# Attention on one core: bursts of two, three, three with a score and a maximum in each pair, statistics in two places, four PSUM banks for maxima and three for scores and items

## The chip, the core and the metric

The kernel runs on one core of a Trainium2 chip. Five engines work side by side and wait for each other through semaphores: TensorE (PE; its weight loads have rows of their own, PEld), VectorE (DVE), ScalarE (ACT), GpSimd (POOL) and SyncE (SP), which issues the DMA transfers. The metric is the time of the whole program on the device, in microseconds; lower is better.

## What is computed

A layer with cross attention, self attention, a GELU layer and a mixture of eight experts, for 8 batches of 512 tokens of width 256. The change lies in the attention, which is run twice for each batch (once against a context, once against itself), with 16 heads of 16:

```python
def _mha(x, ctx, mask, qw, qb, kw, kb, vw, vb):
    q = _split_heads(x @ qw + qb)
    k = _split_heads(ctx @ kw + kb)
    v = _split_heads(ctx @ vw + vb)
    scores = jnp.einsum('bqhd,bkhd->bhqk', q, k) / np.sqrt(D // H).astype(np.float32)
    ...
    probs = jax.nn.softmax(scores, axis=-1)
    out = jnp.einsum('bhqk,bkhd->bqhd', probs, v)
    return out.reshape(x.shape[0], x.shape[1], D)
...
ca = _mha(input_tensor, ctx_tensor, ctx_attn_mask, ...)
x = _self_output(ca, input_tensor, co_w, co_b, co_g, co_be)
sa = _mha(x, x, None, ...)
x = _self_output(sa, x, so_w, so_b, so_g, so_be)
```

`_self_output` is a product with a 256 x 256 matrix, a residual and a layer norm.

## The kernel before

The work is written out by hand, engine by engine; each engine runs its list in order. The attention phase has 16 **units** (8 batches, cross and self). A unit has 64 scores and 64 maxima. A **score** (`score`, L993) is a matmul of keys by queries for one head and 128 keys, 128 x 512 in one PSUM bank; ScalarE takes its exponential into SBUF (L739). A **maximum** (`maximum`, L982) is the same product turned, queries by keys; VectorE reduces it to the negative row maximum (L798). These maxima of a head go back, through POOL (L531, L533) and two DMAs in `keep_maxima` and `load_maxima` (L420, L431), as two more rows of the stacked queries, so that the score comes out with the maximum taken off. Maxima therefore run 34 places (`LEAD`) ahead of scores, into the next unit. Both kinds use only one half of the array's rows (52 or 50 of 128): which half is the head's last bit, so two matmuls in different halves can run side by side.

A unit is cut into 8 **blocks** of 8 scores, and a block into three **bursts** (`BLOCK_OF`). TensorE's list in a block is: burst one, a **values** product (`values`, L1005: four heads' exponentials by V, of the block before), burst two, the block's two **items** (`BLOCK_ITEMS`), burst three, a values product of this block. Items are the projections of neighbouring units: `k`, `q` (12 rows of L918 for two, evicted by ScalarE, L657), `v` (L918, evicted by ScalarE, L672), `o` (L918, evicted by VectorE, L774), and transposes: `at` (L955, evicted by VectorE's reciprocal and product, L761, L763), `tb` and `in` (L910, evicted by ScalarE, L655). A sign ahead of the name says of which unit they are: `>` the next, `>>` the one after, `<` the one before.

PSUM has eight banks: four in a **ring** for scores and items (`RING_BANKS`), handed out in TensorE's order by `places`, three for maxima (`MAX_BANKS`), one for values. Before TensorE writes a bank it waits for whoever reads it. For the ring:

```python
first = n < RING_BANKS or starting <= n < starting + RING_BANKS
bank[key] = (n % RING_BANKS, None if first else order[n - RING_BANKS])
```

and for maxima, in `maximum`, `pe.wait_ge(max_made, u * 64 + m - MAX_BANKS + 1)`: the reduction three places back with three banks.

VectorE's list in a burst is its reductions, then **moments** (statistics for a layer norm, L334 to L342: of a unit's sum by `SUM_MOMENTS`, of the input two units ahead by `X_MOMENTS`, which only units with a cross unit two places on have), then in burst two the items it evicts. ScalarE's list is a burst's exponentials, in even blocks after burst one the copy of the attention output (L725), and after burst two its items. The lists of POOL and SP have fixed places of their own (`POOL_ITEMS`, `period`).

Of the kernel before, what the change touches and what calls it, by code (L numbers as in the profile page):

```python
# [36 lines left out]
CHUNKS = ((0, 4), (4, 3))  # L37
CAP = T + GR

RING_BANKS, MAX_BANKS = 4, 3  # L40
BLOCK_OF = ((0, 1, 2), (3, 4, 5), (6, 7))
BLOCKS, BURSTS = H * QT // 8, 3 * H * QT // 8
LEAD = 34
AHEAD = 4
# [6 lines left out]
MAX_ROWS, SCORE_ROWS = MASK_ROW + 2, MAX_ROW + 2  # L51
STACKED = ((0, 1, 0), (0, 0, 1))

BLOCK_ITEMS = ((">k0", ">q0"), ("<at3", ">k1"), ("<tb1", "at0"), ("<o0", "<o1"),
               (">q1", ">v0"), ("at1", ">v1"), ("tb0", ">>in0"), ("at2", ">>in1"))
X_MOMENTS = {1: (0,), 3: (1,), 4: (2,), 5: (3,), 7: (4,)}
SUM_MOMENTS = {11: (0,), 12: (1, 2), 13: (3,), 14: (4,)}
WEIGHT_LOADS = ((0, 2), (2, 4), (4, 8))
WEIGHT_ORDER = (1, 0, 2, 3, 4, 5, 6, 7)
START_ITEMS = ["in0", "in1", "k0", "q0", "k1", "q1", "v0", "v1", ">in0", ">in1"]  # L60
# [20 lines left out]
def present(name, before, after, after2):  # L81

    if name.startswith("<"):
        return bool(before)
    if name.startswith(">>"):
        if not after2:
            return False
        return after2[0] or kind_of(name) not in ("ctx", "norm")
    if name.startswith(">"):
        return bool(after)  # L90
    return True
# [8 lines left out]
def places(units):  # L100
# [3 lines left out]
    for u, now in enumerate(units):  # L104
        before = units[u - 1] if u else None
        after, after2 = (units[u + n] if u + n < len(units) else None for n in (1, 2))
        for block, items in enumerate(BLOCK_ITEMS):
            for burst, scores in enumerate(BLOCK_OF):
                order += [(8 * block + e, u) for e in scores]
# [65 lines left out]
def attention_phase(nc, ctx, A, scratch):  # L175
# [125 lines left out]

    def max_place(n):

        m = n ^ 1 if n % 8 in (4, 5) else n
        return m // 16, m // 8 % 2, m // 2 % 4, m % 2

    def spread_row(name):
# [37 lines left out]
    def sum_moments(dve, step, u):  # L345
        if step == 0:
            dve.wait_ge(sum_made, u * 2 + 2)
            if u:
                dve.wait_ge(t_aggr, u * QT)
        if step < QT:  # L350
            spread(dve, 1, sum_tok, t_stats, step)
        else:
            if u:
                dve.wait_ge(t_normed, u * QT)
            gather(dve, 1, t_stats, t_aggr, t_var, u)
# [7 lines left out]
    with nc.Block() as block:  # L363
# [284 lines left out]
        def _(act):  # L648
# [83 lines left out]
            def period(u, par, now, before, after, after2):  # L732
                for burst in range(BURSTS):
                    block, part = burst // 3, burst % 3
                    for e in (8 * block + k for k in BLOCK_OF[part]):
                        act.wait_ge(score_mm, u * 64 + e + 1)
# [6 lines left out]
                    if part == 1:  # L743
                        for name in BLOCK_ITEMS[block]:
                            if present(name, before, after, after2):
# [7 lines left out]
        def _(dve):  # L753
# [25 lines left out]
            def x_moments(step, u, b):  # L779
                if step == 0:  # L780
                    dve.wait_ge(x_in, u * 16 + 16)
                    if positive(b):
                        dve.wait_ge(x_aggr, b * QT)
                if step < QT:
                    spread(dve, 0, x_tok[:, u % KEPT], x_stats, step)
                else:
                    if positive(b):
                        dve.wait_ge(x_normed, b * QT)
                        dve.wait_ge(x_root, b)
                    gather(dve, 0, x_stats, x_aggr, x_var, b)  # L790
# [82 lines left out]
            def period(u, par, now, before, after, after2):  # L873
                for burst in range(BURSTS):
                    block, part = burst // 3, burst % 3
                    for m in (8 * block + k + LEAD for k in BLOCK_OF[part]):
                        if m < 64:
# [3 lines left out]
                    if before:  # L881
                        for step in SUM_MOMENTS.get(burst, ()):
                            sum_moments(dve, step, u - 1)
                    if after2 and after2[0]:
                        for step in X_MOMENTS.get(burst, ()):
                            x_moments(step, u + 2, after2[1])
                    if part == 1:
                        for name in BLOCK_ITEMS[block]:
                            if present(name, before, after, after2):
# [5 lines left out]
        def _(pe):  # L895
            def frees(name, u):
                if isinstance(name, int):
                    return exp_made, u * 64 + name + 1
                kind, n = kind_of(name), int(name[-1])
                return {"in": lambda: (in_up, u * KD + n + 1),  # L900
                        "tb": lambda: (tb_up, u * KD + n + 1),
                        "k": lambda: (qk_up, u * 4 + 2 * n + 1),
                        "q": lambda: (qk_up, u * 4 + 2 * n + 2),
                        "v": lambda: (v_made, u * 2 + n + 1),
                        "at": lambda: (at_norm, u * NG + n + 1),
                        "o": lambda: (sum_made, u * 2 + n + 1)}[kind]()
# [64 lines left out]
            def maximum(u, m):  # L971
                g, i, qt, half = max_place(m)
                pair = 2 * g + i
                if m % 32 == 0:
                    pe.wait_ge(k_in, 96 * (2 * u + m // 32 + 1))
                    pe.wait_ge(q_in, 96 * (2 * u + m // 32 + 1))
                    if m == 0:
                        pe.wait_ge(mask_in, 32 * u + 32)
                if positive(u * 64 + m - MAX_BANKS + 1):
                    pe.wait_ge(max_made, u * 64 + m - MAX_BANKS + 1)  # L980
                block = slice(BLOCK * half, BLOCK * half + MAX_ROWS)
                pe.matmul(ps[:, max_bank(u, m)], qst[block, u % 2, pair, qt * P:(qt + 1) * P],  # L982
                          kst[block, u % 2, pair, :],
                          start=True, stop=True).then_inc(max_mm, 1)

            def score(u, e, par):
                g, kt, i, half = e // 16, e // 4 % 4, e // 2 % 2, e % 2
                pair = 2 * g + i
                bank, before = bank_of[e, u]
                if before:  # L990
                    pe.wait_ge(*frees(*before))
                block = slice(BLOCK * half, BLOCK * half + SCORE_ROWS)
                pe.matmul(ps[:, bank], kst[block, par, pair, kt * P:(kt + 1) * P],  # L993
                          qst[block, par, pair, :], start=True, stop=True).then_inc(score_mm, 1)
# [51 lines left out]
                    item(name, u, *now)  # L1046

            def period(u, par, now, before, after, after2):
                def of_burst(scores):
                    return [(8 * block + k, 8 * block + k + LEAD) for k in scores]  # L1050

                def highest(m):
                    if m < 64:
                        maximum(u, m)
                    elif after:
                        maximum(u + 1, m - 64)

                for block in range(BLOCKS):
                    if block % 2 == 0:
                        pe.wait_ge(nm_in, 32 * (u * NG + block // 2 + 1))  # L1060
                    (e0, m0), (e1, m1), (e2, m2) = of_burst(BLOCK_OF[0])
                    score(u, e0, par)
                    score(u, e1, par)
                    highest(m0)
                    highest(m1)
                    score(u, e2, par)
                    highest(m2)
                    if block:
                        values(u, (2 * block - 1) // QT, (2 * block - 1) % QT, par)
                    elif before:  # L1070
                        values(u - 1, NG - 1, QT - 1, 1 - par)
                    (e0, m0), (e1, m1), (e2, m2) = of_burst(BLOCK_OF[1])
                    score(u, e0, par)
                    highest(m0)
                    score(u, e1, par)
                    score(u, e2, par)
                    highest(m1)
                    highest(m2)
                    for name in BLOCK_ITEMS[block]:
                        if present(name, before, after, after2):  # L1080
                            item(name.strip("<>"), *whose(name, u, now, before, after, after2))
                    (e0, m0), (e1, m1) = of_burst(BLOCK_OF[2])
                    score(u, e0, par)
                    score(u, e1, par)
                    highest(m0)
                    highest(m1)
                    values(u, 2 * block // QT, 2 * block % QT, par)

            run(pe, start, period, end)


# [1300 lines left out]
```

## Time and profile before

| | us |
|---|---|
| median of the runs shown (1821.68 to 1825.79) | 1823.74 |
| the profiled execution | 1824.35 |
| its span | 1822.6 |
| TensorE busy in the span | 1693.1 |
| VectorE | 1432.2 |
| ScalarE | 1206.0 |
| POOL | 1167.4 |

The profile is of one execution. The span runs from the first to the last instruction; the profiled time has little beside it. A TensorE that is busy is not always at its peak: the ends of matmuls are modelled, and a short wait shows in the row of a weight load (PEld), in brackets, as idle time before it and who ended it.

### The profile page before, as it was taken

How to read it: one execution, taken by the hardware profiler on the slowest of the kernel's cores; microseconds unless marked ns; L12 is line 12 of the kernel's file. 1: busy time of each engine (PE TensorE's matmuls, PEld its weight loads, DVE VectorE, ACT ScalarE, POOL GpSimd, SP SyncE). 2: the span in 40 equal slices, each digit the busy share in tenths (PEclk: the TensorE clock that was granted, in tenths of full speed). 3: DMA queues.
4: the chain of work that ended last, by engine and by line, in shares of the span. 5: the costliest groups of instructions: out<-in, count | busy, mean ns of one | idle time of the engine just before them, and what ended most of it. 6: DMA issues, size and time to landing. Idle time of an engine off the chain costs nothing. (4 is left out here: it accounts for less than half of the span.)

```text
span 1822.6 us, 35167 instructions
## 1 busy us (share of the span) xinstructions
PE 1693.1 (93%) x11784; PEld 1230.7 (68%) x11784; DVE 1432.2 (79%) x2810; ACT 1206.0 (66%) x2256; POOL 1167.4 (64%) x1062
## 2 busy tenths in 40 slices
PE   3999999999999999999979989829999999999996
PEld 2445555555555555555447888819999999999996
DVE  4889888888888888888827898876877777778874
ACT  2377777777777777777755545417777777777773
POOL 5457556675656755545457556655777778778776
PEclk8699999999999999999999999959999999999998
DMA  6656655556655546555318475646777677776772
GB/s 168 128 121 127 121 138 124 117 120 124 131 126 131 117 116 121 121 126 115 95 45 323 165 269 198 240 137 241 207 234 230 215 240 219 239 226 214 240 231 49
DMA packets 122921, 303.04 MB, mean 166 GB/s; under 512 B 24794, under 2 KB 44890, under 8 KB 122484
## 3 DMA queue, kind: packets, MB, share of 16 engines
q1 hardware_dynamic: 107860, 279.97, 53.7%
q0 software_dynamic: 13440, 17.93, 4.9%
q10 hardware_dynamic: 1440, 2.89, 0.6%
q8 instruction: 94, 1.54, 0.4%
q14 instruction: 87, 0.71, 0.1%
HBM read 198.46 MB, written 102.01 MB: 165 GB/s over the span
## 5 line engine op out<-in xcount | busy, mean ns | idle before, releaser
L798 DVE TENSOR_REDUCE nz<-ps 128x1 f32<-128x512 f32 x1024 | 637.4, 682 | 120.2 <-PE ps L982 117.8
L739 ACT ACTIVATE spare<-ps 128x512 f32<-128x512 f32 x1024 | 542.7, 603 | 136.7 <-PE ps L993 135.5
L2017 POOL TENSOR_TENSOR kq<-slices_f,kq 128x256 fp32r<-128x256 f32 x224 | 301.8, 1436 | 122.0 <-ACT kq L2075 116.0
L982 PE MATMUL ps<-kq 50*128 50x512 f32 x1024 | 306.5, 437 | 13.0 <-DMA kq<-parts_kept 10.8
L993 PE MATMUL ps<-kq 52*128 52x512 f32 x1024 | 280.4, 462 | 1.4 <-ACT spare L739 1.2
L993 PEld LDWEIGHTS ps<-kq 52*128 52x128 f32 x1024 | 113.9, 185 | 248.4 <-ACT spare L739 123.2
L1005 PE MATMUL ps<-spare,vaug 128*32 128x512 f32 x2048 | 273.8, 607 | 0.0
L982 PEld LDWEIGHTS ps<-kq 50*128 50x128 f32 x1024 | 150.3, 189 | 67.8 <-DVE nz L798 49.8
L1929 DVE TENSOR_TENSOR slices_f<-ps_f,slices_f 128x256 f32<-128x256 f32 x224 | 94.0, 420 | 120.3 <-ACT slices_f L2067 105.1
L2174 PE MATMUL ps_f<-kq 128*128 128x256 f32 x896 | 179.9, 284 | 5.9 <-DVE kq L1893 5.9
L2008 POOL DMA_INDIRECT out<-x_tok,targets x72 | 137.5, 1910 | 36.7 <-DMA out<-x_tok,targets 23.4
L2174 PEld LDWEIGHTS ps_f<-kq 128*128 128x128 f32 x896 | 145.3, 189 | 6.7 <-DVE kq L1893 6.7
L2067 ACT ACTIVATE slices_f<-ps_f 128x256 f32<-128x256 f32 x224 | 85.1, 380 | 86.3 <-PE ps_f L2174 85.6
L2174 PE MATMUL ps_f<-kq,we_hi 128*128 128x256 f32 x448 | 130.1, 291 | 7.7 <-DVE we_lo L1893 5.8
L1893 DVE TENSOR_TENSOR kq<-we_raw,kq 128x1792 fp32r<-128x1792 f32 x60 | 134.6, 2244 | 0.7
L1893 DVE TENSOR_TENSOR we_lo<-we_raw,we_hi 128x1792 fp32r<-128x1792 f32 x57 | 129.4, 2270 | 0.7 <-ACT we_hi L2054 0.3
L2174 PE MATMUL ps_f<-kq,we_lo 128*128 128x256 f32 x448 | 126.9, 283 | 0.0
L2174 PE MATMUL ps_f<-x_lo,kq 128*128 128x256 f32 x448 | 126.0, 281 | 0.0
L2174 PE MATMUL ps_f<-x_lo,we_hi 128*128 128x256 f32 x448 | 126.0, 281 | 0.0
L2075 ACT ACTIVATE kq<-slices_f 128x256 fp32r<-128x256 f32 x224 | 92.6, 414 | 38.4 <-DVE slices_f L1929 38.4
L531 POOL CAST nsplit<-nzt 128x128 fp32r<-128x128 f32 x64 | 18.6, 290 | 151.1 <-DVE nzt L808 151.1
L1583 PE MATMUL ps_f<-kq 128*128 128x512 f32 x384 | 104.8, 410 | 7.4 <-DVE kq L1380 5.4
(258 smaller groups left out, 4018.2 us busy)
## 6 DMA issues: line engine op xcount, KB each, us to landing
we_raw<-in_experts_w SPq DMA_DIRECT2D x120, 896.0 KB, 5.0
kq<-parts_kept SPq DMA_DIRECT2D x384, 128.0 KB, 4.3
xs<-zeros SPq DMA_DIRECT2D x64, 518.0 KB, 7.6
parts_kept<-parts SPq DMA_DIRECT2D x64, 512.0 KB, 3.0
x_raw<-xs SPq DMA_DIRECT2D x32, 259.0 KB, 2.8
x<-sum_tok SPq DMA_DIRECT2D x16, 512.0 KB, 2.9
x_tok<-x SPq DMA_DIRECT2D x16, 512.0 KB, 4.3
x_tok<-in_x SPq DMA_DIRECT2D x8, 512.0 KB, 4.8
```

Of the source, the lines that this page charges most:

```text
L739: act.activation(probs[:, e % 8], ps[:, bank_of[e, u][0]], ACT.Exp, scale=SCALE).then_inc(exp_made, 1)
L798: dve.tensor_reduce(nz[:, g % 2, place:place + 1], ps[:, max_bank(u, m)], AX.X, ALU.max, negate=True).then_inc(max_made, 1)
L982: pe.matmul(ps[:, max_bank(u, m)], qst[block, u % 2, pair, qt * P:(qt + 1) * P], kst[block, u % 2, pair, :], start=True, stop=True).then_i ...
L993: pe.matmul(ps[:, bank], kst[block, par, pair, kt * P:(kt + 1) * P], qst[block, par, pair, :], start=True, stop=True).then_inc(score_mm, 1)
L1005: ins = pe.matmul(ps[32 * j:32 * j + 32, OUT], vaug[:, par, kt, G * g + j], probs[:, (4 * kt + j) % 8], start=kt == 0, stop=kt == QT - 1, ...
L1583: ins = pe.matmul(out, l_, r_, start=n == 0, stop=n == len(terms) - 1)
L1893: dve.tensor_tensor(w_lo[n % 2][:, c], w_raw[:, c], w_hi[n % 2][:, c].bitcast(F32), ALU.subtract).then_inc(wlo_made, 1)
L1929: dve.tensor_tensor(u_f[:, pq % UPS], ps[:, slot_banks[q][0], GR:2 * GR], silu[:, pq % UPS], ALU.mult).then_inc(u_made, 1)
L2008: pool.indirect_dma_start(out=scratch["out"], in_=eo[:, n % 2, t], in_offset=None, out_offset=bass.IndirectOffsetOnAxis(ap=targets[:, n % ...
L2017: pool.tensor_tensor(u_lo[:, it], u_f[:, pq % UPS], u_hi[:, it].bitcast(F32), ALU.subtract).then_inc(ulo_made, 1)
L2075: act.activation(u_hi[:, it], u_f[:, pq % UPS], ACT.Copy).then_inc(uhi_made, 1)
L2174: ins = pe.matmul(ps[:, slot_banks[q][0], c * GR:(c + 1) * GR], left, right, start=m == 0, stop=m == len(terms) - 1)
```

## The change

Two constants hand one PSUM bank from the ring to the maxima: three for scores and items, four for maxima. The bursts of a block become 2, 3, 3 scores. In each burst TensorE's order is now one score, one maximum, one score, one maximum, and so on; `max_place` swaps every two maxima, so that the maximum of a pair uses the half of the array that its score does not. In three blocks (1, 5 and 7) the two items change places, so that the attention transpose `at` comes second. The moments of the input move to bursts 1 and 4 (blocks 0 and 1), those of the sum to bursts 12 and 13 (block 4). Engines' work is otherwise the same, and so are the lists of POOL and SP.

```diff
-RING_BANKS, MAX_BANKS = 4, 3
-BLOCK_OF = ((0, 1, 2), (3, 4, 5), (6, 7))
+RING_BANKS, MAX_BANKS = 3, 4
+BLOCK_OF = ((0, 1), (2, 3, 4), (5, 6, 7))
...
-BLOCK_ITEMS = ((">k0", ">q0"), ("<at3", ">k1"), ("<tb1", "at0"), ("<o0", "<o1"),
-               (">q1", ">v0"), ("at1", ">v1"), ("tb0", ">>in0"), ("at2", ">>in1"))
-X_MOMENTS = {1: (0,), 3: (1,), 4: (2,), 5: (3,), 7: (4,)}
-SUM_MOMENTS = {11: (0,), 12: (1, 2), 13: (3,), 14: (4,)}
+BLOCK_ITEMS = ((">k0", ">q0"), (">k1", "<at3"), ("<tb1", "at0"), ("<o0", "<o1"),
+               (">q1", ">v0"), (">v1", "at1"), ("tb0", ">>in0"), (">>in1", "at2"))
+X_MOMENTS = {1: (0, 1, 2, 3), 4: (4,)}
+SUM_MOMENTS = {12: (0,), 13: (1, 2, 3, 4)}
...
-        m = n ^ 1 if n % 8 in (4, 5) else n
+        m = n ^ 1
...
-                def of_burst(scores):
-                    return [(8 * block + k, 8 * block + k + LEAD) for k in scores]
+                def burst(scores):
+                    for k in scores:
+                        score(u, 8 * block + k, par)
+                        highest(8 * block + k + LEAD)
...
+                    burst(BLOCK_OF[0])
...
+                    burst(BLOCK_OF[1])
...
+                    burst(BLOCK_OF[2])
```

The order on TensorE shows what stands where, and in brackets which semaphores the instruction or the waits just ahead of it name. The semaphores are raised by ScalarE's exponential (`exp_made`), VectorE's reduction (`max_made`) and ScalarE's copy of a key or query product (`qk_up`). First, TensorE in block 0 of a unit, from burst two to the first item (`k0`), before:

```order
L993 MATMUL ps<-kq 128x512 [waits exp_made]
L982 MATMUL ps<-kq 128x512 [waits max_made]
L993 MATMUL ps<-kq 128x512 [waits exp_made] x2
L982 MATMUL ps<-kq 128x512 [waits max_made] x2
L918 MATMUL ps<-ctx_hi,w_hi 128x512 [waits ctx_lo_made,exp_made]
L918 MATMUL ps<-ctx_lo,w_hi 128x512
```

The same place now:

```order
L993 MATMUL ps<-kq 128x512 [waits exp_made]
L982 MATMUL ps<-kq 128x512 [waits max_made]
L993 MATMUL ps<-kq 128x512 [waits exp_made]
L982 MATMUL ps<-kq 128x512 [waits max_made]
L993 MATMUL ps<-kq 128x512 [waits exp_made]
L982 MATMUL ps<-kq 128x512 [waits max_made]
L918 MATMUL ps<-ctx_hi,w_hi 128x512 [waits ctx_lo_made,exp_made]
L918 MATMUL ps<-ctx_lo,w_hi 128x512
```

Scores and maxima take turns, and the exponential that the first row of L918 waits for is now that of the first score of this burst; before, it was the last score of burst one. Second, TensorE in the same block, from the end of the second item (`q0`) over burst three to the first burst of block 1, before:

```order
L918 MATMUL ps<-a_hi,w_lo 128x512
L993 MATMUL ps<-kq 128x512 [waits exp_made] x2
L982 MATMUL ps<-kq 128x512 [waits max_made] x2
L1005 MATMUL ps<-spare,vaug 32x512 [waits v_made,ev_made,exp_made]
L1005 MATMUL ps<-spare,vaug 32x512 x3
L993 MATMUL ps<-kq 128x512 [waits qk_up] x2
```

And now:

```order
L918 MATMUL ps<-a_hi,w_lo 128x512
L993 MATMUL ps<-kq 128x512 [waits exp_made]
L982 MATMUL ps<-kq 128x512 [waits max_made]
L993 MATMUL ps<-kq 128x512 [waits qk_up]
L982 MATMUL ps<-kq 128x512 [waits max_made]
L993 MATMUL ps<-kq 128x512 [waits qk_up]
L982 MATMUL ps<-kq 128x512 [waits max_made]
L1005 MATMUL ps<-spare,vaug 32x512 [waits v_made,ev_made,exp_made]
```

The two scores that wait for the copies of `k0` and `q0` stood behind the values product, in block 1; they are now the second and third score of burst three itself.

## Rows read from the trace of the kernel before

**Rows 1.** Busy time of the attention stretch; the last columns are PEclk, DMA share, GB/s.

```profile
69.00:950.00 881.00, 871.52 (x5667) 452.70 (x5665) 730.40 (x1425) 655.73 (x1246) 530.60 (x550) 0.99 0.53 118
```

**Rows 2.** Waits of weight loads in it: total us, times, longest.

```profile
PEld ps L982 <- DVE nz L798: 39.8, 136, 0.4
```

**Rows 3.** Timeline, unit 8, block 0, bursts one and two: start, us, engine.

```profile
507.85 0.68 DVE L798 TENSOR_REDUCE nz<-ps 128x1 f32<-128x512 f32 x1
...
508.33 0.40 PE L993 MATMUL ps<-kq 52*128 52x512 f32 x1
508.58 0.18 PEld L982 LDWEIGHTS ps<-kq 50*128 50x128 f32 x1 [0.29 <-DVE nz L798]
...
509.00 1.06 PE L1005 MATMUL ps<-spare,vaug 128*32 128x512 f32 x8
510.00 0.49 PE L993 MATMUL ps<-kq 52*128 52x512 f32 x1
...
510.00 0.49 PE L982 MATMUL ps<-kq 50*128 50x512 f32 x1
510.10 0.19 PEld L993 LDWEIGHTS ps<-kq 52*128 52x128 f32 x2
510.13 0.60 ACT L725 ACTIVATE ev<-ps 128x512 f32<-128x512 f32 x1 [0.26 <-PE ps L1005]
510.33 0.40 PE L993 MATMUL ps<-kq 52*128 52x512 f32 x2
...
510.63 1.57 ACT L739 ACTIVATE spare<-ps 128x512 f32<-128x512 f32 x3
...
510.90 0.50 PE L918 MATMUL ps<-ctx_hi,w_hi 128*128 128x512 f32 x1
```

**Rows 4.** Timeline, the end of that block's second item, and block 1.

```profile
513.54 0.40 PE L918 MATMUL ps<-a_hi,w_lo 128*128 128x512 f32 x1
...
513.87 0.50 PE L993 MATMUL ps<-kq 52*128 52x512 f32 x2
...
513.97 0.69 ACT L657 ACTIVATE staged<-ps,cols 128x512 f32<-128x512 f32 x1 [0.69 <-PE ps L918]
...
515.53 0.50 PE L993 MATMUL ps<-kq 52*128 52x512 f32 x2
...
515.87 0.40 PE L982 MATMUL ps<-kq 50*128 50x512 f32 x2
...
516.07 1.08 ACT L739 ACTIVATE spare<-ps 128x512 f32<-128x512 f32 x2 [0.43 <-PE ps L993]
516.11 0.40 PE L993 MATMUL ps<-kq 52*128 52x512 f32 x1
...
516.44 0.64 PE L1005 MATMUL ps<-spare,vaug 128*32 128x512 f32 x4
```

**Rows 5.** Timeline, unit 8, block 4: eviction of a value product.

```profile
542.02 0.51 PE L993 MATMUL ps<-kq 52*128 52x512 f32 x2
...
542.13 0.60 ACT L672 ACTIVATE vaug<-ps 128x512 f32<-128x512 f32 x1 [0.69 <-PE ps L918]
```

**Rows 6.** Timeline, unit 15: an attention transpose's eviction by VectorE.

```profile
925.22 0.93 PE L993 MATMUL ps<-kq 52*128 52x512 f32 x2
925.33 0.26 DVE L761 RECIPROCAL rden<-ps 128x16 f32<-128x16 f32 x1 [7.68 <-PE ps L955]
925.62 0.42 DVE L763 TENSOR_TENSOR at_tok<-ps,rden 128x256 f32<-128x256 f32 x1
```

**Rows 7.** Timeline, unit 9, block 3: a maximum behind moments of the input.

```profile
584.04 0.18 PEld L982 LDWEIGHTS ps<-kq 50*128 50x128 f32 x1 [0.41 <-DVE nz L798]
```

**Rows 8.** Timeline, SyncE's store and load of maxima, and block 4's first scores.

```profile
522.26 2.59 SPq L420 DMA_DIRECT2D maxima<-nsplit  x4
...
532.12 0.53 SPq L431 DMA_DIRECT2D kq<-maxima  x2
...
535.91 0.50 PE L993 MATMUL ps<-kq 52*128 52x512 f32 x2
```

More of the change, by code:

```diff
@@ L1060, in period @@
                         pe.wait_ge(nm_in, 32 * (u * NG + block // 2 + 1))
[L1061 to L1067, printed above, removed]
+                    burst(BLOCK_OF[0])
                     if block:
@@ L1071, in period @@
                         values(u - 1, NG - 1, QT - 1, 1 - par)
[L1072 to L1078, printed above, removed]
+                    burst(BLOCK_OF[1])
                     for name in BLOCK_ITEMS[block]:
@@ L1081, in period @@
                             item(name.strip("<>"), *whose(name, u, now, before, after, after2))
[L1082 to L1086, printed above, removed]
+                    burst(BLOCK_OF[2])
                     values(u, 2 * block // QT, 2 * block % QT, par)
```

## The prediction

> **What bounds the kernel now.** I read the profile in this order: busy time of the attention stretch, the waits in it, one block of it as a timeline of TensorE, then the engines that release TensorE there. The change touches attention alone, from 69 to 950 us of the span. There TensorE is busy 871.52 of 881 us at a granted clock of 0.99 (2.4 GHz), VectorE 730.40, ScalarE 655.73 [rows 1]. So TensorE's own queue sets the pace: what lengthens it lengthens the kernel, one for one, and what VectorE or ScalarE do counts only where TensorE waits for them. A busy TensorE row still hides short waits, so I look at its weight loads: 136 loads of a maximum waited for VectorE [rows 2]. There are 128 blocks, so this is about one wait in each.
>
> The timeline of unit 8, block 0 shows it [rows 3]. The third score starts at 508.33; the maximum beside it should start with it, but finds all three banks of maxima taken, and starts at 508.58, right after the reduction that began at 507.85 and took 0.68 (507.85 + 0.68 = 508.53; so 0.05 from release to start). The values product behind it starts at 509.00, 0.67 after the score. In a block without this wait the same step is 516.11 to 516.44, 0.33 [rows 4]. One wait costs 0.34 us.
>
> The other thing to see is what a burst costs when nothing waits: first pair to second 0.33 (510.00 to 510.33), later pairs 0.24 (515.87 to 516.11), last pair to what follows 0.33 [rows 3, 4]. Two matmuls of a pair start together, whether they are two scores, two maxima, or one of each (510.00) [rows 3]. So pairing a score with a maximum, and bursts of 2, 3, 3 in place of 3, 3, 2, leave TensorE's own work as it is: eight pairs and three bursts a block in both.
>
> **The change part by part.**
>
> *A fourth bank for maxima.* A maximum then waits for a reduction one earlier. One reduction takes 0.68, and a load that waits stands 0.29 [rows 3], so the reduction before it is over in time and all 136 waits go: 136 x 0.34 = 46 us gained. The bounds are 0 and 46; I take 46, since in the new order no more than three maxima follow each other before a values product or an item gives VectorE time.
>
> *One bank less in the ring of scores and items.* Ten uses of the ring in a block (2 scores, 3 scores, 2 items, 3 scores) now go through three banks. Counting back three in that order: the first item takes the bank of the third score (the first of burst two), the second item that of the fourth, and in burst three the scores take the banks of the fifth score, of the first item and of the second item. With four banks each of these was one further back. Two of them become late.
>
> First, the first item behind the third score's exponential. In burst two the third score is now the first of the burst. From its start to the start of the item 0.90 us pass without waits (510.00 to 510.90: the same three pairs) [rows 3]. Its exponential starts 0.54 after it (515.53 to 516.07) [rows 4]; two exponentials take 1.08 and three 1.57, so the first takes 0.59 [rows 3, 4]; with 0.05 from release to start this is 1.18. The wait is 0.28. In even blocks ScalarE copies the attention output first (510.13, 0.60), and the exponential starts 0.63 after the score (510.00 to 510.63) [rows 3]: 0.37. Over 64 odd and 64 even blocks: 64 x 0.28 + 64 x 0.37 = 42 us. No row of before shows an item that waited for an exponential, so the 0.05 is carried over from the maximum. From below the wait may be 0, if the weights of the item are in the array by then; from above 0.05 becomes the 0.11 that ScalarE needs from the end of an item to its copy (542.02 to 542.13) [rows 5], 0.06 x 128 = 8 us more.
>
> Second, the last score of burst three behind the second item's eviction. Without waits it starts 0.33 + 0.24 = 0.57 after the burst [rows 3, 4]. A key or query product is copied by ScalarE from 0.10 after the burst's start, in 0.69 (513.87, 513.97) [rows 4]: 0.79, with 0.05 the bank is free at 0.84, a wait of 0.27. A matmul that waited runs 0.49 in place of 0.40, and its follower starts 0.42 behind (508.58 to 509.00) in place of 0.33 [rows 3]: 0.09 more, together 0.36. The out products go through VectorE; I take the same 0.36. A value product is copied in 0.60 from 0.11 (542.02, 542.13) [rows 5]: 0.28. An attention transpose, with an idle VectorE, is divided from 0.11 to 0.82 after the next score (925.22; 925.33; 925.62 + 0.42 = 926.04) [rows 6]: 0.39 in the same way. By block the second items are q, at, at, o, v, at, in, at: 0.36 + 0.39 + 0.39 + 0.36 + 0.28 + 0.39 + 0.36 + 0.39 = 2.92 us a unit, 47 us in 16 units (the last unit has fewer items; I count it like the others). The bounds are 0, if the copies began at once, and 0.06 more for each, if the release takes the 0.11 of the item: 55. That "at" now comes second, not first, makes this neither better nor worse: with "at" first the other item would be the late one.
>
> *Seams between row halves.* Each score is now followed by a maximum in the other half of the array, and the next score uses that maximum's half again: five such seams inside the bursts of a block, one before. The one before is in burst two, from the maximum of 510.00 to the score of 510.33; its step is 0.33, against 0.34 at 515.53 where halves alternate, and the weights of 510.33 were loaded from 510.10, under the running matmuls [rows 3, 4]. I cost the seams at nothing. The Trainium skill, "TensorE: Matmul & The Clock Gate", section "Part 3: Packing small matmuls — row/col tiling", has a rule that a weight load overlaps a running matmul only where its row group differs; by that each new seam would expose a load, and the sum would be 97 us higher. The trace disagrees: the load at 510.10 ran under a matmul of its own half.
>
> *Moments in two bursts.* The statistics move to where two products without a maximum run (2.97 us, 510.90 to 513.87) [rows 3, 4] and VectorE has nothing else; that hides them. Before, a maximum that came behind them waited 0.41 [rows 7]; such waits are already among the 136. If the cover were gone, it would be that price again, in the few units that have them.
>
> *POOL and SP.* Their lists do not change, but the last maximum of a group of 16 now stands in burst three, behind the items, so the row of maxima is turned, split and stored later. The load of group 2 was issued at 532.12 (to 532.65) and block 4, which waits for it, began at 535.91 [rows 8]. Its input comes some 2 us later, block 4 itself some 1.5 us later by the terms above; what is left of the 3.3 us from 532.65 to 535.91 hides it.
>
> **The sum.** 42 + 47 - 46 = +43 us. The profiled execution took 1824.35 us (span 1822.6), the median is 1823.74; 1824.35 + 43 = 1867.
>
> **The rivals.**
>
> *Faster: four banks of maxima and no new waits.* If both new waits were hidden, only the gain remains: 1824 - 46 = 1778. For it: ScalarE is idle a quarter of the stretch [rows 1]. Against: the exponential and the copies start as soon as the matmul is done, and their length alone (0.60, 0.69) exceeds the time that three banks leave. It decides where score to free bank falls under 0.90 and item to free bank under 0.57. Chance 0.06.
>
> *About the same: one of the two waits.* If the items start without waiting, 47 - 46 gives 1825; if only the items wait, 42 - 46 gives 1820. Half-hidden waits lie between these and the forecast. Chance 0.20.
>
> *Slower still: the later rows of maxima.* If group 2 arrives 1.5 us after block 4 wants it, each of some 15 units adds 1.5: 1867 + 23 = 1890. The store of that row was issued by 522.26 + 2.59 = 524.85, and the load could follow only at 532.12, so it is slow to land [rows 8]. Chance 0.12.
>
> *The seams cost a load.* 4 new seams x 128 blocks x 0.19 (a load, 510.10) [rows 3] = 97 us: 1867 + 97 = 1964. Against it stands the load at 510.10, under running matmuls [rows 3]. Chance 0.03. The rule of the Trainium skill, "TensorE: Matmul & The Clock Gate", Part 3, would have it so.
>
> **How the numbers follow.** The forecast has 0.59, from 1846 (the items' wait half hidden) to 1883 (both upper bounds). 2% of this kernel, about what a measurement can tell, is 36 us: 1787 and 1860. Slower by more holds most of the forecast (0.52) and the last two rivals (0.15): 0.67. Faster by more is the first rival: 0.06. Within 2%: 0.27. The range leaves out the first rival, the seams and the lower half of the second: 1832 to 1890.
>
> **What would show it.** Right: loads of maxima no longer wait for VectorE; the first weight load of each item waits 0.3 to 0.4 for an exponential, and in each block the load of the last score waits for "staged", "vaug", "at_tok" or "sum_tok"; attention ends about 43 us later, and the rest is the same length. Wrong: items starting 0.90 after the burst, or copies that free the bank by 0.57; a wait for the DMA of the maxima at a block's start; or a granted clock under 0.99 in attention, where TensorE now pauses more.

## The result and the profile after

The changed kernel takes 1873.53 us (median of 1870.26 and 1876.80) against 1823.74: a ratio of 1.0273, 95% interval [1.0256, 1.0290]. It is slower. The profiled execution took 1870.26 us, its span is 1868.5; that is 45.9 us more than the profiled execution of before.

The loss lies in the attention. It ended 949 us into the span before and ends 996 us into it now; what follows takes 873 us in both. The busy times of attention and of the rest of the changed kernel (PE, PEld, DVE, ACT, POOL, then the granted clock, as in [rows 1]):

```profile
69.00:996.00 927.00, 877.82 (x5660) 420.30 (x5656) 739.43 (x1422) 660.98 (x1246) 528.40 (x546) 0.99 0.51 112
996.00:1868.00 872.00, 786.47 (x6016) 755.82 (x6016) 663.93 (x1308) 537.46 (x989) 601.38 (x475) 0.96 0.66 216
```

TensorE is busy 877.82 us, 6 more than in [rows 1], in a stretch 46 us longer: the time went into pauses of TensorE, at the same granted clock of 0.99. The waits of its weight loads, from 69 to 940 us, name them (engine, line, who released it: us in total, times, longest):

```profile
PEld ps L918 <- ACT spare L739: 50.7, 74, 0.7
...
PEld ps L910 <- ACT spare L739: 30.7, 43, 0.7
...
PEld ps L993 <- DVE at_tok L763: 18.3, 59, 0.7
PEld ps L993 <- ACT staged L655: 13.3, 57, 0.3
PEld ps L993 <- ACT staged L657: 11.9, 30, 0.6
PEld ps L993 <- DVE sum_tok L774: 7.8, 14, 0.6
PEld ps L993 <- ACT vaug L672: 6.9, 15, 0.5
```

The line of [rows 2], maxima that wait for VectorE's reduction, is gone. In its place stand the first weight load of an item (L918 and L910, 117 loads) that waits for an exponential, and a score (L993) that waits for the eviction of an item. A wait in brackets is idle time of the weight loader, part of which always lies there; what TensorE loses is read from its starts. The timeline of the changed kernel, unit 8, block 0, bursts two and three:

```profile
529.71 0.50 PE L993 MATMUL ps<-kq 52*128 52x512 f32 x1
...
530.34 1.57 ACT L739 ACTIVATE spare<-ps 128x512 f32<-128x512 f32 x3
...
530.99 0.19 PEld L918 LDWEIGHTS ps<-ctx_hi,w_hi 128*128 128x128 f32 x1 [0.74 <-ACT spare L739]
530.99 0.50 PE L918 MATMUL ps<-ctx_hi,w_hi 128*128 128x512 f32 x1 [0.30 <-ACT spare L739]
...
533.95 0.50 PE L993 MATMUL ps<-kq 52*128 52x512 f32 x1
...
534.06 0.69 ACT L657 ACTIVATE staged<-ps,cols 128x512 f32<-128x512 f32 x1 [0.69 <-PE ps L918]
...
534.29 1.00 PE L993 MATMUL ps<-kq 52*128 52x512 f32 x2
...
534.79 0.18 PEld L993 LDWEIGHTS ps<-kq 52*128 52x128 f32 x1 [0.55 <-ACT staged L657]
...
535.23 1.07 PE L1005 MATMUL ps<-spare,vaug 128*32 128x512 f32 x8
```

From the burst's first score to the item 1.28 us pass (529.71 to 530.99), against 0.90 without waits [rows 3]: 0.38. The last score of burst three starts 0.84 after the burst (533.95 to 534.79), when the copy that began at 534.06 and took 0.69 is over, against 0.57; the values product comes 0.44 behind it: 1.28 for the burst, against 0.57 + 0.33 = 0.90, so 0.38. The items between take 2.96 (530.99 to 533.95), as before (2.97); in six of the eight blocks they take some 0.06 more.

An odd block, block 1 of the same unit, where the second item is an attention transpose divided by VectorE:

```profile
537.89 0.50 PE L993 MATMUL ps<-kq 52*128 52x512 f32 x1
...
539.08 0.50 PE L918 MATMUL ps<-ctx_hi,w_hi 128*128 128x512 f32 x1 [0.21 <-ACT spare L739]
...
541.09 0.50 PE L993 MATMUL ps<-kq 52*128 52x512 f32 x1
...
541.49 0.42 DVE L763 TENSOR_TENSOR at_tok<-ps,rden 128x256 f32<-128x256 f32 x1
...
541.97 0.18 PEld L993 LDWEIGHTS ps<-kq 52*128 52x128 f32 x1 [0.28 <-DVE at_tok L763]
...
542.40 1.07 PE L1005 MATMUL ps<-spare,vaug 128*32 128x512 f32 x8
```

The item starts 1.19 after the score, a wait of 0.29; the last score starts 0.88 after its burst, when the division is over at 541.91, and the values product 1.31 after it, 0.41 more than without waits. Here the second score waited too, for the first item's copy (541.09 to 541.50 in place of 0.33).

From first score to first score a unit takes 57.69 us in the changed kernel and took 54.45 before, 55.0 to 55.4 in the units with moments of the input. Over the first 15 units this is 43.3 us. The last unit, to the end of its last product, took 59.7 and takes 63.7.

### The profile page after: what moved, and what is told of

Its sections match the earlier page's. It is cut to its first block and busy times, and to the rows that moved or that the text cites. A ratio compares the mean times of both kernels' runs of the same rounds, so it can differ in the third digit from the quotient of the medians.

```text
span 1868.5 us, 35167 instructions
## 1 busy us (share of the span) xinstructions
PE 1700.1 (91%) x11784; PEld 1199.2 (64%) x11784; DVE 1443.9 (77%) x2810; ACT 1211.5 (65%) x2256; POOL 1165.8 (62%) x1062
## 5 line engine op out<-in xcount | busy, mean ns | idle before, releaser
L798 DVE TENSOR_REDUCE nz<-ps 128x1 f32<-128x512 f32 x1024 | 645.4, 682 | 122.0 <-PE ps L982 121.3
L982 PE MATMUL ps<-kq 50*128 50x512 f32 x1024 | 391.5, 464 | 11.9 <-DMA kq<-parts_kept 10.3
L993 PE MATMUL ps<-kq 52*128 52x512 f32 x1024 | 386.5, 456 | 9.7 <-ACT spare L739 2.3
L993 PEld LDWEIGHTS ps<-kq 52*128 52x128 f32 x1024 | 167.4, 185 | 312.1 <-ACT spare L739 176.7
L982 PEld LDWEIGHTS ps<-kq 50*128 50x128 f32 x1024 | 168.9, 189 | 24.9 <-issue 12.0
L1994 POOL DMA_INDIRECT out<-x_tok,targets x72 | 132.7, 1843 | 37.1 <-DMA out<-x_tok,targets 23.7
```

Source lines behind the costliest of these rows:

```text
L798: dve.tensor_reduce(nz[:, g % 2, place:place + 1], ps[:, max_bank(u, m)], AX.X, ALU.max, negate=True).then_inc(max_made, 1)
L1994: pool.indirect_dma_start(out=scratch["out"], in_=eo[:, n % 2, t], in_offset=None, out_offset=bass.IndirectOffsetOnAxis(ap=targets[:, n % ...
```

## The experiments

Each is one program, with the statistics of its own comparison with the kernel before (1824.91, 1824.6 and 1822.65 us in the three comparisons). The first group divides the change, the second tests single prices, the third the open questions.

**Four banks for the ring, three for maxima, the rest changed.**

```diff
-RING_BANKS, MAX_BANKS = 3, 4
+RING_BANKS, MAX_BANKS = 4, 3
```

> The changed kernel with only the bank split undone: four banks in the ring, three for maxima; bursts of 2, 3, 3, alternating pairs, items and moments stay as changed. My theory (both waits of TensorE come from the ring of three): no item waits for an exponential and no last score for an item's copy, so about 89 us go. In the new order the fourth reduction back and the third back are both over in time (burst three begins behind the items, and its third maximum needs the third one of burst two, reduced some 0.05 us before), so the waits for maxima do not come back either: 1780 to 1790 us, faster than both kernels. Rival one, the price lies in the order (pairs, seams, items second): about 1870. Rival two, three banks for maxima bring their 46 us of waits back: about 1824.

1828.86 us, ratio 1.0020 [1.0006, 1.0035]: 45 us faster than the changed kernel, but not the 1780 to 1790 expected. No item waits for an exponential any more, but three costs are left. In blocks 2, 6 and 7, whose items are both short, the last score still waits for the copy of the first item, some 0.3 each, 16 us in 16 units. 62 waits for reductions are back, and burst one is 1.05 us a unit longer than in the changed kernel, 17 us. And in five of the units before a cross unit the first key product starts 1.4 late and the unit takes 2.2 to 4.0 longer, 13 us. Together these estimates fill the gap. The waits, and the timeline at a late product:

```profile
PEld ps L982 <- DVE nz L798: 15.0, 62, 0.5
PEld ps L993 <- ACT staged L655: 11.9, 42, 0.3
PEld ps L918 <- ACT spare L739: 9.2, 6, 1.8
```

```profile
291.02 1.26 POOL L533 TENSOR_TENSOR ctx_lo<-ctx_t,ctx_hi 128x512 fp32r<-128x512 f32 x1
...
292.40 0.19 PEld L918 LDWEIGHTS ps<-ctx_hi,w_hi 128*128 128x128 f32 x1 [1.75 <-ACT spare L739]
```

The row puts the wait down to the exponential, which was long done; the product also waits for POOL's split of the context (`ctx_lo_made`), which ended at 292.28. Units without this take 53.68, those with it up to 57.7.

**The bank alone, in the kernel before.**

```diff
-RING_BANKS, MAX_BANKS = 4, 3
+RING_BANKS, MAX_BANKS = 3, 4
```

> The kernel before with only the bank split changed: three banks in the ring, four for maxima, old bursts and old order. My theory: the waits of maxima go (-46), the first item waits for the fourth score, now the first of burst two (+42), and the second score of burst three waits for the copy of the first item where both items are short (blocks 2, 6, 7; 0.4 each, 1.2 us a unit, +19): 1839, between 1830 and 1848. Rival, the order is to blame and the split is a gain: 1824 - 46 = 1778.

1872.92 us, ratio 1.0271 [1.0242, 1.0300]; 1839 was expected. The bank alone costs as much as the whole change. No maximum waits for a reduction here either, but the new waits cost more than that gave. What the expectation left out: with the transpose as the first item, its division stands behind the burst's reductions on VectorE, and the second score of burst three wants its bank. Block 7 takes 7.12 us where it took 5.82. The wait, and one of its places:

```profile
PEld ps L993 <- DVE at_tok L763: 27.4, 39, 1.4
```

```profile
530.32 0.18 PEld L993 LDWEIGHTS ps<-kq 52*128 52x128 f32 x1 [1.10 <-DVE at_tok L763]
```

**The bank and the new order of items, in the kernel before.** The edit of the second experiment, and:

```diff
-BLOCK_ITEMS = ((">k0", ">q0"), ("<at3", ">k1"), ("<tb1", "at0"), ("<o0", "<o1"),
-               (">q1", ">v0"), ("at1", ">v1"), ("tb0", ">>in0"), ("at2", ">>in1"))
+BLOCK_ITEMS = ((">k0", ">q0"), (">k1", "<at3"), ("<tb1", "at0"), ("<o0", "<o1"),
+               (">q1", ">v0"), (">v1", "at1"), ("tb0", ">>in0"), (">>in1", "at2"))
```

> The kernel before with the bank split (three and four) and, of the rest of the change, only the order of the items (attention transpose second in blocks 1, 5, 7). The split alone gave 1873 where I had expected 1839; its trace has 39 waits of scores for the eviction of the attention transpose, 27 us, and blocks 1, 5 and 7 hold most of the excess. My theory: with the transpose first, the second score of burst three takes its bank, and VectorE divides it only behind three reductions and the turn of a group's maxima. With the transpose second its bank goes to the first score of the next block, behind a values product: 1838 to 1848. Rival, the transpose's place does not matter: 1873.

1854.29 us, ratio 1.0170 [1.0148, 1.0193]. It takes back 19 of the 48 us, the most in block 7 (6.20); the waits for `at_tok` fall from 27.4 us to this:

```profile
PEld ps L993 <- DVE at_tok L763: 5.0, 6, 0.8
```

The time lies some 6 to 16 us above the expected 1838 to 1848. The starts fill that: the sum of 1839 behind it had the second score wait for the first item in blocks 2, 6 and 7 alone, but in blocks 1 and 5, where a key or a value product now comes first, burst three also takes 1.07 and 0.99 in place of 0.67, which is 12 us in 16 units.

**The old order of items in the changed kernel.** The reverse of that edit.

> The changed kernel with the old order of items: in blocks 1, 5 and 7 the attention transpose comes first again. The prediction's sentence, that its place is neutral because the other item would be the late one, gives 1870 to 1877. Rival: as in the kernel before with one bank moved, the first item's bank is wanted by the second score of burst three while VectorE still has the burst's reductions ahead of the transpose's division; block 7, whose other item is short, then loses about 1 us a unit and the whole 1883 to 1892, with waits for at_tok of up to 1 us and more.

1879.31 us, ratio 1.0299 [1.0282, 1.0317], 6 us above the changed kernel: just above the 1870 to 1877 expected, and below the rival's 1883 to 1892. Block 7 takes 6.52 in place of 6.23, the other blocks the same to 0.1. In bursts of 2, 3, 3 the place of the transpose is nearly neutral.

**Bursts of 3, 3, 2 in the changed kernel.**

```diff
-BLOCK_OF = ((0, 1), (2, 3, 4), (5, 6, 7))
+BLOCK_OF = ((0, 1, 2), (3, 4, 5), (6, 7))
```

> The changed kernel with bursts of 3, 3, 2 again, pairs still alternating, three banks in the ring, four for maxima. Counting three back: the first item still waits for the first score of burst two (2.4 to 2.7 us a unit), but the second item's bank now goes to the first score of the next block, behind a values product, and the second score of burst three takes the first item's bank, late only where the second item is short (0.07 to 0.2 in blocks 1, 2, 5, 6, 7, 0.8 us a unit). So of the 47 us of the last score some 12 stay: 1836, between 1828 and 1846. Rival, the place of the bursts does not matter: 1873.

1839.05 us, ratio 1.0072 [1.0050, 1.0094], as expected. With two scores in burst three, the bank of the second item is wanted only in the next block. Its waits:

```profile
PEld ps L918 <- ACT spare L739: 51.4, 75, 0.8
PEld ps L910 <- ACT spare L739: 31.9, 44, 1.2
...
PEld ps L993 <- DVE at_tok L763: 0.8, 1, 0.8
```

The items' wait stands as in the changed kernel; the wait of the last score for `at_tok` went from 18.3 us to 0.8.

**Bursts of 2, 2, 4.**

```diff
-BLOCK_OF = ((0, 1), (2, 3, 4), (5, 6, 7))
+BLOCK_OF = ((0, 1), (2, 3), (4, 5, 6, 7))
```

> The changed kernel with bursts of 2, 2, 4; ring of three, four banks for maxima. Counting three back, the first item now takes the bank of the second score, whose exponential is long over, so the items' wait (42 us by my sum) goes except for 0.1 at the second item of the three short blocks (5 us). The wait for the second item's copy stays, at the third score of burst three (47 us). New: the fourth score of that burst takes the bank of its first, whose exponential stands behind that copy on ScalarE: 0.26 in the four blocks whose second item ScalarE copies, 0.1 in the others, 1.4 us a unit, 22 us. 1873 - 42 + 5 + 22 = 1858, between 1845 and 1866. Rival, the items never waited and everything is the last score's: 1873 + 22 = 1895.

1861.34 us, ratio 1.0194 [1.0174, 1.0214], as expected. Now the first item takes the bank of a score in burst one, and its load no longer waits for the exponential; the last scores of the long burst still wait:

```profile
PEld ps L918 <- issue: 32.4, 78, 0.8
...
PEld ps L993 <- DVE at_tok L763: 19.9, 60, 0.7
```

So each of the two waits can be removed without the other. In the run with bursts of 3, 3, 2 the items' wait kept its size: 1.18 or 1.28 from score to item, as in the changed kernel.

**Three banks for each, one left idle.**

```diff
-RING_BANKS, MAX_BANKS = 3, 4
+RING_BANKS, MAX_BANKS = 3, 3
```

> The changed kernel with three banks in the ring and only three for maxima; the eighth bank lies idle. In the run with four and three, 62 loads of maxima still waited for VectorE, 15 us in all. My theory: while the ring of three holds TensorE back by 0.6 to 0.8 us in each block, the reductions keep up, and a fourth bank for maxima buys nothing in the new order: 1873 to 1880. Rival, the fourth bank is worth its 46 us here too: about 1919.

1873.82 us, ratio 1.0277 [1.0252, 1.0302]: the time of the changed kernel. Its waits are also the same (117 item loads, no maximum that waits for a reduction):

```profile
PEld ps L918 <- ACT spare L739: 50.6, 74, 0.7
...
PEld ps L910 <- ACT spare L739: 30.6, 43, 0.7
```

The fourth bank for maxima buys nothing here.

**No seams.** In every second pair the maximum goes ahead of the score, so that the halves of the array alternate all through a burst.

```diff
-                        score(u, 8 * block + k, par)
-                        highest(8 * block + k + LEAD)
+                        if k % 2 == 0:
+                            score(u, 8 * block + k, par)
+                        highest(8 * block + k + LEAD)
+                        if k % 2:
+                            score(u, 8 * block + k, par)
```

> The changed kernel with the maximum ahead of the score in every second pair, so that the row halves alternate through a burst and no matmul follows one of its own half; banks, bursts, items, moments as changed. My theory: nothing, 1868 to 1875. Rival (a seam exposes a weight load of 0.19 us, five in a block): 1873 less up to 120 us.

1870.64 us, ratio 1.0249 [1.0228, 1.0270], 3 us under the changed kernel; the two intervals overlap. The edit takes away five seams a block, four that the change brought and the one of before; a load of 0.19 for each would have been 122 us. By the rule of the Trainium skill, "TensorE: Matmul & The Clock Gate", section "Part 3: Packing small matmuls — row/col tiling", a load overlaps a running matmul only where the row groups differ; by it this run would have been some 122 us faster than the changed kernel, an estimate, and it was 3.

**POOL's order.** The first experiment (four and three banks), with POOL's work on `<shifted` ahead of `>max0`.

```diff
-               ">max0", "<shifted", "tb0", ">>in0", ">>ctx0", ">>ctx1", ">>in1", ">max1"]
+               "<shifted", ">max0", "tb0", ">>in0", ">>ctx0", ">>ctx1", ">>in1", ">max1"]
```

> The changed kernel with four banks in the ring and three for maxima, and on POOL the gain and shift of the layer norm ahead of the split of group 0's maxima. In the run with four and three alone the units took 53.7 us where 54.45 stood before, but those ahead of a cross unit 56 to 57.7, where the first key product waited for POOL's split of the context: POOL had stood 1.44 us for the turned maxima with the shift still to do. My theory: with that wait filled all units take about 53.7; 1825 - 15 x 0.75 - 6 x 0.6 + 4 (a longer last unit) = 1813, between 1808 and 1820. Rival, POOL is late for another reason: 1829.

1833.93 us, ratio 1.0046 [1.0028, 1.0063], not 1813. The late products shrink from 9.2 us to 3.7, but the maxima, split later now, come late themselves:

```profile
PEld ps L993 <- DMA kq<-maxima: 16.4, 5, 3.3
...
PEld ps L918 <- ACT spare L739: 3.7, 6, 0.7
```

This is the prediction's rival of late rows of maxima, in a kernel where POOL has less room. In each of the five waits or right behind it the granted clock also fell, and the unit that begins there takes 1.1 to 3.1 longer than the 53.7 of a unit without either, 12 us in all. Unit 6, behind its wait, in 8 us (TensorE's busy time, then the clock):

```profile
404.00:412.00 8.00, 7.53 (x28) 0.58 0.42 133
```

**Maxima 36 places ahead.** The first experiment, with the last maximum of a group of 16 in burst two again, not in burst three.

```diff
-RING_BANKS, MAX_BANKS = 3, 4
+RING_BANKS, MAX_BANKS = 4, 3
-LEAD = 34
+LEAD = 36
```

> The changed kernel with four banks for ring and three for maxima, as in the run of 1829, and maxima 36 places ahead of scores in place of 34. The last maximum of a group of 16 then stands in burst two, not in burst three. Theory (POOL late by that maximum): the late first products before cross units go, and the time falls to 1808 to 1818. Rival (POOL late for another reason): no change, 1826 to 1832.

1859.0 us, ratio 1.0191 [1.0169, 1.0213]: neither 1808 to 1818 nor 1826 to 1832. The late key products are gone, but the first maximum of the next unit, which waits for that unit's keys and queries from memory, now comes too early. The waits, and one of 15 places, in block 3:

```profile
PEld ps L982 <- issue: 38.9, 15, 3.5
...
PEld ps L918 <- ACT spare L739: 0.4, 1, 0.4
```

```profile
549.94 0.18 PEld L982 LDWEIGHTS ps<-kq 50*128 50x128 f32 x1 [2.46 <-issue]
```

The profile names no releaser. The code's waits ahead of this maximum are those for keys, queries, their mask row and the reduction; VectorE had no reduction left. Behind nine of the fourteen waits in units 1 to 14 the granted clock fell as well, as here in unit 7, and the items of block 3 took 4.3 to 4.6 in place of 2.94, 14 us in all:

```profile
494.00:498.00 4.00, 4.00 (x22) 0.57 0.43 154
```

1859 - 39 - 14 = 1806 is what would be left, an estimate, just under the 1808 to 1818 of the theory that POOL is late by that maximum; the row of L918 speaks for it too, but no run has the one without the other.

**Pairs, items and moments, without the bank and the bursts.** The changed kernel, with two lines as before:

```diff
-RING_BANKS, MAX_BANKS = 3, 4
-BLOCK_OF = ((0, 1), (2, 3, 4), (5, 6, 7))
+RING_BANKS, MAX_BANKS = 4, 3
+BLOCK_OF = ((0, 1, 2), (3, 4, 5), (6, 7))
```

> The changed kernel with two constants back, four banks for ring and three for maxima and bursts of 3, 3, 2: pairs of a score and a maximum, the new items and moments stay. Theory: the late first products of the run with four and three banks (1829) come from POOL, which gets the last maximum of a group of 16 only in burst three; with 3, 3, 2 that maximum stands in burst two again, so those products start in time, no score or item waits for ScalarE, and some 60 short waits for reductions (15 us) remain: 1800 to 1812. Rival: POOL is late for another reason, or the reductions bind as in the kernel before: 1818 to 1830.

1806.92 us, ratio 0.9907 [0.9892, 0.9922], as expected: faster than both kernels. Its waits, then the place that was late in the first experiment:

```profile
PEld ps L982 <- DVE nz L798: 10.1, 34, 0.5
...
PEld ps L918 <- ACT spare L739: 0.4, 1, 0.4
```

```profile
285.91 1.28 POOL L533 TENSOR_TENSOR ctx_lo<-ctx_t,ctx_hi 128x512 fp32r<-128x512 f32 x1
...
288.40 0.19 PEld L918 LDWEIGHTS ps<-ctx_hi,w_hi 128*128 128x128 f32 x1 [0.34 <-issue]
```

34 waits for reductions are left of 136 [rows 2]. POOL's split ends at 287.19, 1.21 ahead of the product. A unit takes 53.3 us (median).

**The moments alone, in the kernel before.**

```diff
-X_MOMENTS = {1: (0,), 3: (1,), 4: (2,), 5: (3,), 7: (4,)}
-SUM_MOMENTS = {11: (0,), 12: (1, 2), 13: (3,), 14: (4,)}
+X_MOMENTS = {1: (0, 1, 2, 3), 4: (4,)}
+SUM_MOMENTS = {12: (0,), 13: (1, 2, 3, 4)}
```

> The kernel before with the statistics alone moved to bursts 1 and 4, 12 and 13. Theory: the units that hold statistics of the input lose their 0.6 us of waits, six units: 1819 to 1822. Rival: four statistics in one burst hold up the reductions behind them, and maxima, which have three banks here, wait for them: 1826 to 1832.

1818.62 us, ratio 0.9978 [0.9969, 0.9987], just under the 1819 to 1822 expected: 4 us faster. Units with moments of the input take no longer than the others (54.4). The row of [rows 2] is little less:

```profile
PEld ps L982 <- DVE nz L798: 36.2, 130, 0.6
```

Put together, with the new pairs, items and moments throughout:

| us | bursts 3, 3, 2 | bursts 2, 3, 3 |
|---|---|---|
| four for the ring, three for maxima | 1806.92 | 1828.86 |
| three for the ring, four for maxima | 1839.05 | 1873.53 |

The bank costs 32 or 45 us, the bursts 22 or 34, and pairs, items and moments give 16. The moments by themselves gave 4 in the kernel before; pairs and items were not tried apart. Of the 32, 8 lie in the last unit, which took 58.1 us with four ring banks and 66.4 with three.

## Why the prediction came out as it did

The forecast was 1867, the measured median 1873.53; the sum said +43, the two profiled executions differ by 45.9. That the sum came so near is in part luck: with what the runs showed in the place of its terms (below) it would have been 43 + 50 + 6 - 50 = 49.

*What bounds the kernel: right.* TensorE's pauses account for the loss; VectorE's and ScalarE's busy times changed by 9 and 5 us.

*Item behind the third score's exponential, 42 us: right.* 0.29 and 0.38 were measured where 0.28 and 0.37 stood. Over 64 blocks each that is 43 us. The sum left out that the items themselves then take a little longer, 0.36 a unit, 6 us.

*Last score behind the second item, 47 us: right in place and size.* 0.38 for a key or query product where 0.36 stood, 0.41 for a transpose behind a product of the same block where 0.39 stood; over all blocks of units 1 to 14 it is 3.1 us a unit, 50 in 16. Bursts of 3, 3, 2, which take most of it away, gave 34 us; in that run 71 loads of scores still waited for copies (`staged`).

*Fourth bank for maxima, -46 us: right in size, wrong in its cause.* The size can be read from the starts. Without waits the three bursts of eight blocks take 8 x (0.90 + 0.90 + 0.67) = 19.8 us a unit. In units 1 to 14 of the kernel before they took 22.9, 3.1 more, and 2.9 of that lies in bursts with a maximum that waited: 3.1 x 16 = 50 us. In the changed kernel burst one takes 0.67 everywhere, and what bursts two and three have above the lengths without waits lies where the two new waits are. The step said that the fourth bank removes the 136 waits. Three banks for maxima, with everything else changed, have no such wait either and the same time (1873.82). With four ring banks, and so without the pauses of the items, 34 or 62 of them are back. What I take from the three runs, and what none of them shows by itself: the pairs spread the maxima, and the pauses that the ring puts into TensorE's queue give VectorE the rest of the time. In the changed kernel the bank was given away for nothing. In the kernel before, where moving it took the waits away too, no run tells whether the fourth bank or the ring's pauses did it. The 16 us of the run with pairs, items and moments are no price for the 102 waits that it lacks, as its bursts still take 21.6 us a unit, 1.9 above those without waits.

*"at" second neither better nor worse: nearly right here, wrong in the old bursts.* In the changed kernel the old order costs 6 us; with bursts of 3, 3, 2, the old pairs and three ring banks it cost 19. The step looked only for which item is late, not at VectorE's queue: a transpose that comes first is divided behind the burst's reductions.

*Seams at nothing: right* (1870.64 without them). *Moments hidden: right;* they even gave 4 us, which the sum left among the 136 waits.

*POOL and SP hidden: right for the changed kernel;* no score in it waited for a load of maxima. But the cover is thin and is the cover of the slower TensorE: with four ring banks and the same bursts the context was split up to 1.4 us late, and with POOL's order changed the maxima were.

*The last unit, counted like the others:* it took 4.0 us more where the others took 2.9. TensorE's work in it is the same; the sums over its windows, before and after:

```profile
sum 60.00, PE 52.65; mean PE 6.58
```

```profile
sum 64.00, PE 52.91; mean PE 6.61
```

*The rivals.* "One of the two waits", at 1820 or 1825, did not come: both waits were there in full. Kernels in which one was taken away took 1839 and 1861, as some of the other stayed or grew with it. "Four banks and no new waits" at 1778 isn't reached by any run; the best has 1806.92.

## What to carry to other kernels

Before a buffer moves from one pool to another, count back in the queue for every user of the pool that shrinks, and set the time from use to release against the time that the queue takes over that distance; both new waits came out of that to 0.02 us, and three of the experiments missed where such a count left a user out. A wait that vanishes with a change need not be the merit of the part that was meant to remove it: give that part alone, or take it alone back; in the changed kernel the fourth bank did nothing. Of a bundle, try the corners: the parts that cost (bank, bursts) hid a part that gained 16 us.

## What the runs showed of the hardware

The granted clock falls below full in the last unit, where TensorE has pauses, in all these kernels, and by how much differs between them. In the two runs with long waits earlier, POOL's order and maxima 36 places ahead, it also fell in or behind most of these waits, as shown there, which cost 1 to 3 us on top of the wait. In the run with bursts of 3, 3, 2 (1839.05), windows of 8 us (TensorE's busy time, then the clock):

```profile
906.00:914.00 8.00, 6.14 (x36) 0.90 0.45 163
914.00:922.00 8.00, 7.36 (x40) 0.67 0.01 2
922.00:930.00 8.00, 7.43 (x52) 1.00 0.02 4
930.00:938.00 8.00, 7.02 (x28) 0.68 0.01 2
938.00:946.00 8.00, 7.44 (x32) 0.68 0.39 133
```

TensorE spent parts of four of these windows at the lower of its two levels, 1.2 in place of 2.4 GHz (a mean of 0.67, 0.68 or 0.90). It fell there once in a window in which it was busy for 6.14 of 8 us, and once behind one of 7.43; this last unit took 66.4 us, against 59.7 in the kernel before. It makes some microseconds of these comparisons a matter of the end of attention, not of the part that was changed.
